# Reordering the setup and the last stores of a two-layer recurrent kernel

## What was changed

The setup and the very end are rewritten; the blocks between are as they were, apart from the scalar of the step's two VectorE instructions.

- Loads: cond goes to ScalarE's queue; on SyncE's queue the order is x of block 0 in two halves, w0 in two halves, Wh, Wx (before: cond, w0, x, Wx, Wh).
- Layer 0 and layer 1 of block 0: all high-by-high products first, chunk by chunk, then the low ones. The variance product stands between the two groups of layer 0. One warm-up of 11 turns stands where there were two, of 9 and 5.
- The squares of w0 move from VectorE and GpSimd to ScalarE; the low parts of w0 are all VectorE's.
- The first state is written as a scaled fp16 pair into `h_parts` and step 0 multiplies it; the sixteen fp32 products are gone.
- Both maxima are bounded by a sum over partitions on TensorE (a product with ones); GpSimd's reduction is gone.
- Scaling and splitting Wh goes chunk by chunk, on ScalarE with one VectorE subtraction per chunk.
- The last four time steps are summed, transposed and stored two by two, the last pair's stores on two queues.
- Buffers are declared in another order.

```diff
@@ SyncE
-            for q in range(NQ):
-                sp.dma_start(cond_rows[quarter(q)], cond_quarters[q]).then_inc(cond_in, 16)
-            load_weight(w0_raw, w0, w0_in)
-            load(0)
-            load_weight(wx_raw, wx, wx_in)
+            load_first()
+            load_w0()
             load_weight(wh_raw, wh, wh_in)
+            load_weight(wx_raw, wx, wx_in)
...
-            store(NBLK - 1, 1)
+            sp.wait_ge(y_rows_ready, (NBLK - 1) * NG + 3)
+            for q in range(NQ):
+                store_end(sp, q, 0, GROUP)
+            sp.wait_ge(end_rows_ready, 1)
+            for q in range(NQ):
+                store_end(sp, q, GROUP, 2)
+            sp.wait_ge(end_rows_ready, 2)
+            for q in range(NQ // 2):
+                store_end(sp, q, GROUP + 2, 2)
@@ GpSimd, block -2
-                    for k in (2, 3):
-                        pool.wait_ge(w0_hi_ready, k + 1)
-                        g.tensor_tensor(part_chunks(w0_lo, k), raw_chunks(w0_raw, k),
-                                        part_chunks(w0_hi, k).bitcast(FP32), ALU.subtract).then_inc(w0_ready, 1)
...
-                    pool.wait_ge(max_ready, 1)
-                    g.partition_all_reduce(wh_max_all[:], wh_max[:], P, bass.bass_isa.ReduceOp.max).then_inc(max_all_ready, 1)
@@ GpSimd, block -1
+                    pool.wait_ge(xs_lo_ready, NG)
+                    scale_in(1, 0, par)
                     for m in range(FC):
                         x1_sum(0, m, 1 - par)
-                        scale_in(1, m, par)
-                    for grp in range(NG):
-                        xs_low(1, grp)
+                    for grp in range(1, NG):
+                        scale_in(1, grp, par)
+                        xs_low(1, grp - 1)
+                    xs_low(1, NG - 1)
@@ VectorE, the first state
+                dve.wait_ge(up_ready[0], 1)
+                link(v.tensor_scalar(cond_up_t[:], cond_t[:], cond_up, None, ALU.mult))
+                link(v.tensor_copy(h_parts[:, :, 0, :], cond_up_t[:]))
+                v.tensor_tensor(h_parts[:, :, 1, :], cond_up_t[:], h_parts[:, :, 0, :],
+                                ALU.subtract).then_inc(h_hi_ready[0], 1)
@@ VectorE, block -1
+                    setup_scale(0)
+                    setup_first_state()
+                    setup_wh_max()
+                    dve.wait_ge(var_done, 1)
+                    v.tensor_scalar(d_var[:], setup_ps, EPS, None, ALU.add).then_inc(d_var_ready, 1)
+                    setup_scale(1)
                     setup_d()
-                    setup_wh_max()
                     first_block()
@@ VectorE, first_block
-                for m in range(FC):
-                    scale_out(0, m)
-                    turn_in(1, m, 1)
-                    if m:
-                        x1_low(m - 1)
-                    if m < 2:
-                        wx_low(m + 2)
-                x1_low(FC - 1)
-                setup_wh()
-
-                dve.wait_ge(xw_ready, FC)
-                dve.wait_ge(first_done, FC)
-                link(v.tensor_tensor(xw[:, 0, :, 0:B], setup_ps, xw[:, 0, :, 0:B], ALU.add))
+                turn_in(1, 0, 1)
+                scale_out(0, 0)
+                turn_in(1, 1, 1)
+                scale_out(0, 1)
+                wx_low(2)
+                x1_low(0)
+                scale_out(0, 2)
+                wx_low(3)
+                x1_low(1)
+                scale_out(0, 3)
+                x1_low(2)
+                turn_in(1, 2, 1)
+                x1_low(3)
+                turn_in(1, 3, 1)
+                for k in range(FC):
+                    wh_difference(k)
+                link(v.tensor_tensor(first_down[:], wh_down, cond_down, ALU.mult))
@@ ScalarE, block -1 (after the four high parts of Wx)
+                    for k in range(3):
+                        wh_scaled(k)
+                    x1_high(0, 0, 0)
+                    wh_scaled(3)
+                    x1_high(0, 1, 0)
+                    wh_high(0)
+                    wh_high(1)
+                    x1_high(0, 2, 0)
+                    wh_high(2)
+                    x1_high(0, 3, 0)
+                    wh_high(3)
+                    xs_high(1, 0)
...
+                    for k in range(FC):
+                        wh_low(k)
+                    xs_high(1, 1)
+                    xw_out(0, 0, 0)
+                    xs_high(1, 2)
+                    xw_out(0, 1, 0)
+                    xw_out(0, 2, 0)
+                    xw_out(0, 3, 0)
+                    xs_high(1, 3)
@@ TensorE
+            def first_layer0():
+
+                pe.wait_ge(xs_hi_ready, NG)
+                for k in range(FC):
+                    pe.wait_ge(w0_hi_ready, k + 1)
+                    high_products(k, w0_hi, xs_hi)
+                setup_max_sum(0)
+                setup_variance()
+                setup_max_sum(1)
+                pe.wait_ge(xs_lo_ready, NG)
+                for m in range(FC):
+                    for k in range(FC):
+                        pe.wait_ge(w0_ready, k + 1)
+                        last = low_products(m, k, w0_hi, w0_lo, xs_hi, xs_lo)
+                    last.then_inc(z_done, 1)
+
+            def first_layer1():
+
+
+                pe.wait_ge(zd_ready, FC)
+                for k in range(FC):
+                    pe.wait_ge(wx_hi_ready, k + 1)
+                    pe.wait_ge(x1_hi_ready, k + 1)
+                    high_products(k, wx_hi, x1_hi)
...
-                    warm_up(9)
-                    setup_variance()
-                    warm_up(5)
-                    pe.wait_ge(w0_ready, FC)
+                    warm_up(11)
+                    first_layer0()
+                    return
+                if i_is(i, -1):
+                    first_layer1()
+                    return
```

More of the change, by code:

```diff
@@ L127, in xs_columns @@
             return xs[:, grp].rearrange("p c t b -> p c (t b)")
-        w_sq, wh_cols = x1[:, 0], x1[:, 1]
+        w_sq, wh_diff = x1[:, 0], x1[:, 1]
+        bias_t = sb("bias_t", [P, FC])
+        cond_rows = sb("cond_rows", [P, P])
+        cond_t = sb("cond_t", [P, FC, B])
+        ys_sq = sb("ys_sq", [P, FC, B])
+        ys_t = sb("ys_t", [P, FC, B])
+        d_var, d_root, d_inv, d_t = (sb(n, [P, FC, B]) for n in ("d_var", "d_root", "d_inv", "d_t"))
+        ones = sb("ones", [P, P])
+        cond_up_t = sb("cond_up_t", [P, FC, B])
+        maxima, max_sums = sb("maxima", [P, 2]), sb("max_sums", [P, 2])
+        exps, exps_up, exps_down = (sb(n, [P, 2], I32) for n in ("exps", "exps_up", "exps_down"))
+        ups, downs = sb("ups", [P, 2]), sb("downs", [P, 2])
+        cond_up, wh_up, cond_down, wh_down = ups[:, 0:1], ups[:, 1:2], downs[:, 0:1], downs[:, 1:2]
+        first_down = sb("first_down", [P, 1])
+        table_warm = sb("table_warm", [P, FC])
+        ys_over_time = over_time(ys_t[:], GROUP)
         rec_ps = [pb(f"rec_ps{i}", (P, FC // 2, 2, P)) for i in range(2)]
@@ L137, in cond_resid_kernel @@
         setup_ps = h_ps[:, :, 0, :]
-        w0_in, wx_in, wh_in, cond_in, bias_in = (sem(n) for n in ("w0_in", "wx_in", "wh_in", "cond_in", "bias_in"))
-        x_loaded = sem("x_loaded")
+        max_ps = [rec_ps[k][:, 0, 0, 0:1] for k in range(2)]
+        wx_in, wh_in, cond_in, bias_in = (sem(n) for n in ("wx_in", "wh_in", "cond_in", "bias_in"))
+        w0_in = [sem(f"w0_in{h}") for h in range(2)]
+        x_loaded, x_first_half = sem("x_loaded"), sem("x_first_half")
+        zeros_ready, ones_ready = sem("zeros_ready"), sem("ones_ready")
         stored = [sem(f"stored{k}") for k in range(2)]
@@ L143, in cond_resid_kernel @@
             sem(n) for n in ("cond_ready", "ys_sq_ready", "w_sq_ready", "d_var_ready", "d_root_ready"))
[L144 to L147, removed]
+        var_done = sem("var_done")
+        max_ready, max_summed, up_ready = ([sem(f"{n}_{w}") for w in ("cond", "wh")]
+                                           for n in ("max_ready", "max_summed", "up_ready"))
+        w0_hi_ready, w0_ready, wx_hi_ready, wh_scaled_ready, wh_hi_ready, wh_diff_ready, wh_ready, dve_done = (
+            sem(n) for n in ("w0_hi_ready", "w0_ready", "wx_hi_ready", "wh_scaled_ready", "wh_hi_ready", "wh_diff_ready",
+                             "wh_ready", "dve_done"))
+        wx_ready = [sem(f"wx_ready{h}") for h in range(2)]
         x_turned, xs_ready, xs_hi_ready, xs_lo_ready = (
@@ L207, in store, with load_first, load_w0 @@
                                  ).then_inc(stored[pair], 16)
-            cond_quarters = cond.rearrange("b (q n) -> q b n", q=NQ)
-            for q in range(NQ):
-                sp.dma_start(cond_rows[quarter(q)], cond_quarters[q]).then_inc(cond_in, 16)
-            load_weight(w0_raw, w0, w0_in)
-            load(0)
+            def load_first():
+                for half, landed in enumerate((x_first_half, x_loaded)):
+                    ts = slice(half * PAIR, (half + 1) * PAIR)
+                    for q in range(NQ):
```

(173 more changed lines are left out.)

70 lines of the change are left out of this document (20 added, 50 removed).

## What the kernel has to compute

```python
# x (32, 512, 512), cond (32, 512); w0, Wx, Wh (512, 512); b (512)
ys = cond / sqrt(512)
d = rsqrt(einsum('bi,io->bo', ys * ys, w0 * w0) + 1e-8)
x = x + einsum('bsi,io->bso', x * ys[:, None, :], w0) * d[:, None, :]
xw = einsum('ntd,dh->nth', x, Wx) + b
h = cond                                # first state
for t in range(512):
    h = tanh(xw[:, t] + h @ Wh)
    out[:, t] = x[:, t] + h
```

## Baseline

| | before |
|---|---|
| median of 3 runs | 1269.4 us (1269.09 to 1273.81) |
| the profiled execution's own time | 1272.69 us |
| its span in the profile | 1270.9 us |
| mean granted TensorE clock | 0.986 of full speed |
| TensorE matmul busy | 1251.3 us, 98% |
| VectorE busy | 949.7 us, 75% |
| GpSimd busy | 653.4 us, 51% |
| ScalarE busy | 569.9 us, 45% |
| chain that ended last, TensorE's share | 97% |

### One profiled run, no edit

The page is one execution under the profiler, slowest core; times in us unless marked ns, Lnnn a source line. Parts: engine busy times, 40 slices in busy tenths (PEclk is TensorE's granted clock), DMA queues, the critical chain, the costliest instruction groups (busy, mean ns, idle before and its releaser), DMA issues.

```text
span 1270.9 us, 47013 instructions
## 1 busy us (share of the span) xinstructions
PE 1251.3 (98%) x19692; PEld 1017.6 (80%) x19692; DVE 949.7 (75%) x3751; ACT 569.9 (45%) x2449; POOL 653.4 (51%) x513
## 2 busy tenths in 40 slices
PE   8799999999999999999999999999999999999997
PEld 7688888888888888888888888888888888888875
DVE  6667777777777777777777777777777777777766
ACT  3134444444444544444444444454444444444432
POOL 4645555654555655555565455555555556545410
PEclk8699999999999999999999999999999999999999
DMA  8102222213323312222321232231232222123012
GB/s 168 33 3 69 59 61 68 49 39 68 69 52 69 68 33 55 68 63 58 68 58 31 69 68 52 69 68 37 50 69 67 53 69 62 26 67 68 19 35 52
DMA packets 139923, 73.33 MB, mean 58 GB/s; under 512 B 6976, under 2 KB 138176, under 8 KB 139712
## 3 DMA queue, kind: packets, MB, share of 16 engines
q1 hardware_dynamic: 139136, 70.35, 24.9%
q10 hardware_dynamic: 576, 0.00, 0.0%
HBM read 36.77 MB, written 33.55 MB: 55 GB/s over the span
## 4 chain that ended last, share of the span: by engine, by line
PE 97%; POOL 1%; DVE 1%; issue 1%; DMA 0%; SPq 0%; ACT 0%; ACTq 0%
PE mm_ps L641 22%; PE rec_ps L701 19%; PE mm_ps L643 19%; PE mm_ps L642 18%; PE rec_ps L682 17%; PE mm_ps L613 1%; PE h_ps L621 1%; PE mm_ps L607 1%; PE h_ps L632 0%; DMA w_raw<-in_L_cond_weight_dram 0%; POOL x L251 0%; DVE x L333 0%; POOL xs L239 0%; SPq L211 0%; SPq L192 0%
## 5 line engine op out<-in xcount | busy, mean ns | idle before, releaser
L539 ACT ACTIVATE h_parts<-pre 128x64 f16<-128x64 f32 x1024 | 254.8, 249 | 639.1 <-DVE pre L459 639.1
L452 DVE SCALAR_TENSOR_TENSOR pre_hi<-rec_ps,wh_down,xw 128x64 f32<-128x64 f32 x1024 | 243.6, 279 | 246.5 <-PE rec_ps L701 245.4
L682 PEld LDWEIGHTS rec_ps<-h_parts,wh_lo 128*128 128x128 f16 x8192 | 239.5, 96 | 138.7 <-issue 131.0
L701 PE MATMUL rec_ps<-h_parts,wh_hi 128*128 128x64 f16 x8192 | 320.8, 192 | 0.0
L251 POOL TENSOR_TENSOR x<-zd,x_t 128x512 f32<-128x512 f32 x128 | 164.3, 1283 | 288.4 <-DVE zd L430 281.7
L682 PE MATMUL rec_ps<-h_parts,wh_lo 128*128 128x32 f16 x8192 | 290.8, 177 | 0.8 <-ACT xw L534 0.8
L701 PEld LDWEIGHTS rec_ps<-h_parts,wh_hi 128*128 128x128 f16 x8192 | 269.9, 97 | 0.3
L459 DVE SCALAR_TENSOR_TENSOR pre<-rec_ps,wh_down_lo,pre_hi 128x64 f32<-128x64 f32 x1024 | 238.7, 275 | 0.0
L641 PE MATMUL mm_ps<-x_hi,wx_lo 128*128 128x512 f32 x512 | 224.0, 437 | 7.3 <-DVE wx_lo L400 5.9
L256 POOL TENSOR_TENSOR x_lo<-x,x_hi 128x512 fp32r<-128x512 f32 x124 | 159.7, 1288 | 138.0 <-ACT x_hi L529 138.0
L641 PE MATMUL mm_ps<-xs_hi,w_lo 128*128 128x512 f32 x512 | 221.4, 432 | 0.0
(11 more groups left out here) (63 smaller groups left out, 1044.8 us busy)
## 6 DMA issues: line engine op xcount, KB each, us to landing
x_rows<-in_x_dram SPq DMA_DIRECT2D x128, 256.0 KB, 5.2
out_dram<-y_rows SPq DMA_DIRECT2D x256, 128.0 KB, 3.1
w_raw<-in_L_cond_weight_dram SPq DMA_DIRECT2D x4, 256.0 KB, 4.4
wx_raw<-in_L_cond_Wx_dram SPq DMA_DIRECT2D x4, 256.0 KB, 8.5
wh_raw<-in_L_cond_Wh_dram SPq DMA_DIRECT2D x4, 256.0 KB, 10.7
bias_t<-in_L_cond_b_dram ACTq DMA_DIRECT2D x4, 0.5 KB, 2.0
cond_rows<-in_cond_dram SPq DMA_DIRECT2D x4, 16.0 KB, 1.7
```

Source lines behind the costliest of these rows:

```text
L452: v.scalar_tensor_tensor(out=pre_hi[:, HALVES[half]], in0=rec_ps[half][:, :, 0, 0:B], scalar=wh_down[:], in1=xw[:, par, HALVES[half], s * ...
L539: a.activation(h_parts[:, HALVES[half], 0, :], pre[:, HALVES[half]], ACT.Tanh).then_inc(h_hi_ready[half], 1)
L682: mm(rec_ps[half][:, m % 2, 1, 0:B], wh_lo[:, k, cols(m)], h_parts[:, k, 0, :], start=(m % 2 == 0 and k == 0), stop=False, skip_group_chec ...
L701: last = mm(rec_ps[half][:, m % 2, :, 0:B], wh_hi[:, k, cols(m)], h_parts[:, k, :, :], start=False, stop=(m % 2 == 1 and k == FC - 1), ski ...
```

## Measured

New time over old: 0.9869, so faster.

| | before | after |
|---|---|---|
| median | 1269.24 us (4 runs) | 1254.33 us (4 runs, 1253.1 to 1254.6) |
| ratio | | 0.9869, 95% interval 0.9851 to 0.9887 |
| span of the profiled execution | 1270.9 us | 1252.4 us |
| its own time | 1272.69 us | 1254.22 us |
| mean granted TensorE clock | 0.986 | 0.993 |

The medians differ by 14.9 us and the two spans by 18.5 us. The ratio in the table is not the quotient of these two medians (0.9882); by it the gain is 16.6 us, and the median of all 32 runs that were taken of the kernel before, 1270.9 us, gives the same 16.6 us. So the gain is 15 to 17 us. The runs of the kernel before fall between 1268.2 and 1273.8 us, lower with a mean clock of 0.990 to 0.991 and higher with 0.986 to 0.988, and its profiled one is among the longer; sums over the two traces therefore come out 2 to 4 us too large.

The account below looks back on a forecast made before the run. TensorE fills 98% of the span, so only setup and the end can move. An earlier layer 1 end, about 1 us given back and about 1 us saved at the end were summed to 16 us saved: 1253 us, range 1247 to 1260.

Parts of the forecast that it names:

- Reduction named, but not sized: In setup, the change takes out the GpSimd reduction behind which the sums for layer 1 queued; no size given.
- the stall of 5.8 us between the layers: TensorE's stall between layer 0 and layer 1 of block 0, 5.8 us, counted among 20 us of setup beyond the products.
- the half clock behind it: After the stall TensorE runs at half clock, a product taking 0.43 us; counted among the same 20 us.
- High-by-high products first: Setup begins with products needing only high parts: 16 done near 15 us, variance near 20 us, layer 0 near 30 us.
- VectorE then sets the pace: After layer 0, VectorE's maxima, scales, d and ten pieces come before the fourth chunk of layer 1, at about 36 us.
- The fp32 products of the first state: Setup's fp32 products, 1.55 us for a chunk, four times over; taking them out removes about 6 us.
- The half clock behind the new hole: TensorE idles before layer 1, so half clock for part of it: 48 products take 11 to 21 us, ending at 48 to 57.
- given back in the first blocks: The first blocks give back perhaps 1 us while GpSimd finishes the low parts of block 1.
- The shorter end: At the kernel's end, a shorter last sum, transpose and store save about 1 us.
- the forecast for layer 1: Layer 1 of block 0 ends at 48 to 57 us against 67.7 us before.

## Looking back

### Why the prediction was right

The forecast was 1253 us, in a range of 1247 to 1260 us, and faster with 0.92; 1254.33 us were measured against 1269.24 us (ratio 0.9869, interval 0.9851 to 0.9887). Direction and sum were right. What it said of the causes was partly wrong, and part of the nearness of the number is luck.

**The main cause.** The gain comes above all from taking one reduction over partitions off GpSimd. In the kernel before GpSimd was free at 25.8 us and did its next useful work at 38.64 us; the reduction of Wh's maximum between them showed 0.38 us busy, with 5.8 and 6.7 us of nothing on either side. The first sum for layer 1, whose input was ready at 30.0 us, waited behind it. TensorE ended layer 0, stood empty from 37.5 to 43.3 us, and then ran most of layer 1 at half clock, 0.43 us a product where 0.23 us is the price at full clock. With nothing changed but this reduction, replaced by a product with ones on TensorE, the kernel took 1258.7 us against 1270.6 us: 11.8 us, seven to eight tenths of a gain of 15 to 17 us (ratio 0.9909, interval 0.9882 to 0.9936). With the reduction put into the changed kernel, its result unused, the kernel took 1264.7 us: 10.4 us more (ratios to the kernel before 0.9950 and 0.9869).

**Reduction named, but not sized.** The prediction named the reduction as something behind which GpSimd's sums for layer 1 queued and gave it no price of its own; the stall of 5.8 us between the layers and the half clock behind it stood in its account as costs by themselves. Both are the reduction's effect: with the product with ones on TensorE in its place, both were gone (clock 1.00 from 26 to 52 us).

**High-by-high products first: no gain.** The prediction let TensorE begin with products that need only high parts and had layer 0 done near 30 us (measured 32.4 us, with the clock at half from 21 to 27 us). With TensorE's old order put back into the changed kernel, and all else left, it took 1254.75 us, the same. The forecast that VectorE then sets the pace, up to about 36 us, holds for the new order: VectorE has the normalizer d at 26.7 us (26.6 us before), scales the last chunk of layer 0 at 35.8 us, and TensorE, done at 32.4 us, stands empty for 4.2 us. With the old order the last chunk is scaled at 36.4 us, but layer 1 begins at 35.9 us with no hole, stays at full clock and ends at 47.1 us instead of 49.8 us. That the two kernels take the same time has its reason further on: both then wait for the low parts of block 1, which GpSimd writes until 52.55 us with the new order and until 51.6 us with the old, and the second recurrence result comes at 55.08 and 55.40 us.

**The fp32 products of the first state: counted at 6 us, worth 4.6 us alone and nothing beside the reduction.** They were taken at about 1.5 us a chunk, four times. Left out of the kernel before they saved 4.6 us. Left out once the reduction was gone they saved nothing (1259.6 against 1258.7 us, ratios to the kernel before 0.9914 and 0.9909): at full clock a chunk of them shows 0.97 us, and the time went into waiting for the low part of Wh, 3.8 us instead of 2.0 us. So they may not be added to the reduction's share. This did not spoil the total, since the total was not made by adding these savings, but from the time at which VectorE lets layer 1 begin and from the price of its 48 products at either clock.

**The half clock behind the new hole.** It was forecast to cover part of layer 1, which would end at 48 to 57 us. TensorE waited 4.2 us for VectorE, the granted clock was 0.50 from 36 to 39 us, 0.61 from 39 to 42 us and 1.00 in the stretch from 42 us, and layer 1 ended at 49.8 us, near the early end. The Trainium skill, in "TensorE: Matmul & The Clock Gate", section "What's actually happening", says that the clock is one of two levels, 1.2 GHz after idleness and 2.4 GHz after sustained work. On the two levels and on this fall the trace agrees: in stretches with no change inside, the granted clock is 0.50 or 1.00, and it fell in the 4.2 us of idleness. The fall at 21 us is not covered by that sentence: no idleness stood ahead of it, but the 32 products of 32 columns of the variance.

**What is given back, and the end.** About 1 us was forecast to be given back in the first blocks; it is 2.1 us: the second recurrence result comes 4.21 us behind the first instead of 2.08 us, since TensorE waits 1.8 us for the low parts of block 1, the last of which GpSimd begins at 51.28 us behind a conversion that ScalarE does last. The shorter end was forecast at 1 us and is 1.8 us in the traces (5.55 us from the last step's first VectorE result, 7.35 us before); no run tried it alone.

**How near the number was, and the luck in it.** The terms as written give 15 us and not 16 at the middle of the forecast for layer 1: its end moves from 67.7 to 52.5 us, 1 us is given back, and 1 us is gained at the end. In the traces layer 1 ended 17.9 us earlier, 2.1 us were given back, and 2.7 us were gained later (0.9 us between the third and the last recurrence result, 1.8 us at the end), together 18.5 us. The forecast read its rows from an execution of 1272.69 us and took the saving off the median of 1269.4 us. A saving sized 3 us too small and a start read from a longer execution offset each other, and that was not foreseen.

**What is left over.** The sum on TensorE alone reached 1258.7 us and the whole change 1254.3 us. The traces account for the 4.4 us: 2.4 us at the third recurrence result (59.81 against 57.42 us), 1.0 us up to the last step, where a wait of 0.8 us at the last block's head is gone, and 1.8 us at the end; together the 5.2 us by which the spans of these two single executions differ. With the sum on TensorE alone, TensorE waited 2.0 us for the low part of Wh, done at 52.7 us, and half clock followed; the whole change has it at 45.4 us and no such wait. That the 2.4 us come from this earlier, piecewise splitting of Wh is argued from that wait and was not run by itself. The earlier loads and the order of the buffers were not tried alone either.

### What to carry to other kernels

Look at an engine's idle time on both sides of a rare instruction, not at its busy time: 0.38 us of reduction cost GpSimd 13 us. Once the largest cost is gone, look for what the next wait is before polishing the stretch ahead of it: a new order of products in layers 0 and 1 gained nothing, since block 1's low parts came next. A small reduction over partitions can be a product with ones on TensorE when a bound on the maximum is enough, as for a power-of-two scale. When two costs sit in front of the same wait, remove one and see which wait ends last before adding the other to the sum.

### What was not expected of the hardware

GpSimd's reduction took the same toll in three traces, whatever it waited for: 5.76, 5.70 and 5.79 us of idle time put down to "issue" ahead of it, and 6.68, 7.61 and 7.04 us behind it. In the kernel before its input was ready at 28.9 us and it began at 31.58 us; when the reduction was added to the changed kernel, its input was ready at 21.8 us, long before GpSimd was free at 25.6 us, and it still began at 31.40 us. The Trainium skill, in "GPSIMD Engine Reference", section "Instruction dispatch", states that the first call of a freshly loaded kernel pays about 6 us for loading code, with no instruction in the profile. The stretch ahead of the reduction agrees with that in size (5.7 to 5.8 us), though no trace shows what fills it; a second stretch behind it, of 6.7 to 7.6 us before the next ordinary operation, is in these traces as well.

The clock came back at different speeds: in the kernel before, TensorE worked at half clock from 43.3 to 61.8 us, without a gap from 49 us on and with the fp32 products of 32 columns among the others; in the kernel without these products, with nearly the same start (44.3 us), full clock was back at about 51.3 us. The fp32 products are one difference between the two. But the unchanged kernel's own runs differ in mean clock as well, from 0.986 to 0.991, so one execution against another can be part of it. Why is left open.
